# Routed tiles in a new order, and the second layer's head of group 0 placed among the last of them

## The edit

1. The routed tiles are numbered step by step instead of expert by expert: first the first 128 tokens of each of the 8 experts, then the next 128 of each, leaving out tiles that hold nothing. Tokens of group 0 then lie in tiles 0 to 31, those of group 1 in tiles 0 to 63. Where a token's row stands is worked out in six VectorE operations placed among tiles 4 to 9; before it was four ahead of the first tile.
2. The head of group 0 is taken from phase 3 and given to phase 2, piece by piece at fixed tiles from 42 on, with the first half of group 1's gather, scaling and sum at the end. The functions of the head move into a class `Head` with the same operations. The second half of group 1 moves into the body of group 0, behind the first work of that body.
3. The loops over 8 tiles on ScalarE, VectorE, GpSimd and SyncE are written out for all 72 tiles, and the copies of token numbers on GpSimd go. The rings are smaller: 6 gathered tiles instead of 8, 3 result buffers and 2 hidden buffers instead of 4, one PSUM bank each for `ph` and `py` instead of two. The load of `wd2` is in two halves, and its split stands behind the split of the first two tiles.

```diff
-        lambda: dve.scalar_tensor_tensor(col[:, :], pairs(if8), float(NK), tk[:, :], ALU.mult, ALU.add),
+        lambda: dve.scalar_tensor_tensor(col[:, :], tk[:, :], float(E), pairs(if8), ALU.mult, ALU.add),
+        lambda: dve.tensor_copy(k.step_of[:, kept, :].rearrange("p s k -> p (s k)"), tk[:, :]),
+        lambda: dve.tensor_copy(k.lane_of[:, kept, :].rearrange("p s k -> p (s k)"), lane[:, :]),
...
-                step(V.tensor_scalar(big["first"][:, :], po[:, 0, E:2 * E], float(P), None, ALU.mult))
+                step(V.tensor_copy(big["tiles_of"][:, :], po[:, 0, E:2 * E]))
...
+RX, RY, RH = 6, 3, 2
+class Head:
...
+        self.yg = big["xraw"][:, :, :].rearrange("p b (k d) -> p b k d", d=D)
+        self.xc = sb("xc", [P, SUB, D])
...
+    def gather(self, pool, g, h, b):
+        if h == 0 and b == 0:
+            for n in range(2):
+                reach_then(pool, self.y_in[n], 16 * 4 * g, self.passed("pool"))
+            pool.tensor_copy(self.places[:, :], self.big["place"][:, bass.ds(g * 2 * SUB, 2 * SUB)]).then_inc(
+                self.places_made, 1)
+        if b == 0:
+            reach_then(pool, self.combined, GATHER_HALVES * g + h, self.passed("pool"))
+            reach_then(pool, self.places_made, g + 1, self.passed("pool"))
+        tiles = min(NT, (g + 1) * (G // P) * E) if isinstance(g, int) else NT
+        for k in range(2):
+            at = 2 * (2 * h + b) + k
+            pool.indirect_dma_start(self.yg[:, b, k, :], None, self.A["y"][0:tiles * P, :], bass.IndirectOffsetOnAxis(
+                ap=self.places[:, at:at + 1], axis=0)).then_inc(self.y_in[b], 16)
...
-    RX, R4 = UNROLL, 4
+    R4 = 4
+    NQ = PIECES * TURNS
+    HEAD_PIECES = -(-W1_BLK // P1W)
...
+        draw = [a[:, :, :].rearrange("p b d -> p (b d)") for a in (big["xraw"], head.xc)]
+        half = [slice(n * E * D // 2, (n + 1) * E * D // 2) for n in range(2)]
...
+        pg = [m.pb(f"pg{i}", [P, G]) for i in range(2)]
+        px = [m.pb(f"px{i}", [P, G]) for i in range(2)]
+        ph, py = (m.pb(n, [P, G]) for n in ("ph", "py"))
...
+                def store(n):
+                    sp.wait_ge(y_taken, n + 1)
+                    sp.dma_start(A["y"][n * P:(n + 1) * P, :], yb[:, n % RY, :]).then_inc(y_stored[n % RY], 16)
+                def load_piece(q):
+                    reach(sp, piece_lo, q - PIECES + 1)
+                    sp.dma_start(stage[:, q % PIECES, :], A["w1"][:, q * P1W:(q + 1) * P1W]).then_inc(piece_in[q % PIECES], 16)
+                for n in range(2):
+                    sp.dma_start(draw[n], A["wd2"][:, half[n]]).then_inc(down_in, 16)
                 for q in range(PIECES):
-                    load_piece(q, q)
-                over_turns(sp, body)
-                for n in range(R4):
-                    sp.wait_ge(y_stored[n], 16 * NT // R4)
+                    load_piece(q)
+                sp.dma_start(head.idx, A["idx1"].partition_broadcast(P)).then_inc(head.idx_in, 16)
+                sp.wait_ge(down_lo, 2)
+                head.load(sp, 0)
+                for n in range(NT + 2):
+                    if n >= 2:
+                        store(n - 2)
+                    if n % 2 == 1 and n // 2 + PIECES < NQ:
+                        load_piece(n // 2 + PIECES)
+                    if n == 52:
+                        head.store_x1(sp, 0)
+                    if n == 56:
+                        head.load(sp, 1)
...
+                    if n == 51:
+                        head.turn_x(pe, 0)
+                    if n == 53:
+                        pe.wait_ge(piece_lo, HEAD_PIECES)
+                        head.adapters(pe, 0)
+                    if n == 56:
+                        head.project(pe, 0, 0, 1)
+                    if n == 57:
+                        head.project(pe, 0, 1, 2)
+                    if n == 60:
+                        head.router(pe, 0, 0)
+                    if n == 61:
+                        head.lora_a(pe, 0, 0, 0)
+                    if n == 62:
+                        head.turn_logits(pe, 0)
+                    if n == 64:
+                        head.lora_a(pe, 0, 0, 1)
...
+                split_x(0)
+                split_x(1)
+                act.wait_ge(down_in, 32)
+                for n in range(2):
+                    nc.scalar.copy(dwh[:, half[n]], draw[n]).then_inc(down_hi, 1)
                 act.wait_ge(hid_zero, 1)
-                over_turns(act, body)
+                for n in range(NT + 2):
+                    if n < NT:
+                        silu(n)
+                    if n + 2 < NT:
+                        split_x(n + 2)
+                    if 1 <= n <= NT:
+                        split_hidden(n - 1)
+                    if n == 42:
+                        head.scale(nc.scalar, 0, 0)
+                    if n == 49:
+                        head.scale(nc.scalar, 0, 1)
+                    if n == 52:
+                        head.split_x_hi(nc.scalar, 0)
+                    if n == 54:
+                        head.split_adapters_hi(nc.scalar, 0)
+                    if n == 58:
+                        head.split_y_hi(nc.scalar, 0, 0)
+                    if n == 61:
+                        head.take_logits(nc.scalar, 0)
+                    if n == 62:
+                        head.split_ua_hi(nc.scalar, 0, 0)
+                    if n == 63:
+                        head.copy_logits(nc.scalar, 0)
+                    if n == 65:
+                        head.split_ua_hi(nc.scalar, 0, 1)
+                    if n == 67:
+                        head.route_exp(nc.scalar, 0)
+                head.scale(nc.scalar, 1, 0)
...
+                def place(part):
+                    expert, step, lane = (big[n][:, :, :].rearrange("p s k -> p (s k)") for n in ("expert", "step_of", "lane_of"))
+                    reach(dve, placed, part)
+                    if part == 0:
+                        V.tensor_tensor(own[:, :, :], per_expert(cf_iota), per_pair(expert), ALU.is_lt).then_inc(placed, 1)
+                    if part == 1:
+                        V.tensor_tensor(own[:, :, :], own[:, :, :], per_pair(step), ALU.add).then_inc(placed, 1)
+                    if part == 2:
+                        V.tensor_tensor(own[:, :, :], own[:, :, :], per_expert(big["tiles_of"][:, :]), ALU.min).then_inc(placed, 1)
+                    if part == 3:
+                        V.reduce_sum(start[:, :], own[:, :, :], X).then_inc(placed, 1)
+                    if part == 4:
+                        V.tensor_scalar(start[:, :], start[:, :], float(P), None, ALU.mult).then_inc(placed, 1)
+                    if part == 5:
+                        V.tensor_tensor(big["place"][:, :], start[:, :], lane, ALU.add).then_inc(placed, 1)
...
+                split_x(0)
+                split_x(1)
+                for n in range(2):
+                    dve.wait_ge(down_hi, n + 1)
+                    V.tensor_tensor(dwl[:, half[n]], draw[n], dwh[:, half[n]], ALU.subtract).then_inc(down_lo, 1)
+                for n in range(NT + 2):
+                    if n < NT:
+                        hidden(n)
+                    if n + 2 < NT:
+                        split_x(n + 2)
+                    if n >= 2:
+                        take_y(n - 2)
+                    if 1 <= n <= NT:
+                        split_hidden(n - 1)
+                    if 4 <= n < 10:
+                        place(n - 4)
+                    if n == 11:
+                        head.make_mask(V)
+                        dve.wait_ge(head.mask_made, 1)
+                    if n == 20:
+                        dve.wait_ge(piece_lo, HEAD_PIECES)
+                        head.prepare(V)
+                    if n == 43:
+                        head.combine(V, 0, 0)
+                    if n == 50:
+                        head.combine(V, 0, 1)
+                    if n == 52:
+                        head.split_x_lo(V, 0)
+                    if n == 54:
+                        head.mask_adapters(V, 0)
+                    if n == 55:
+                        head.split_adapters_lo(V, 0)
+                    if n == 58:
+                        head.split_y_lo(V, 0, 0)
+                    if n == 62:
+                        head.split_ua_lo(V, 0, 0)
+                    if n == 63:
+                        head.route_part(V, 0, 0, 1)
+                    if n == 64:
+                        head.route_part(V, 0, 1, 1 + SUB)
+                    if n == 65:
+                        head.route_part(V, 0, 1 + SUB, EXP1)
+                    if n == 66:
+                        head.route_part(V, 0, EXP1, MASKS1)
+                    if n == 68:
+                        head.route_part(V, 0, MASKS1, CUT1)
+                head.combine(V, 1, 0)
...
+                def gather_x(n):
+                    reach(pool, x_turned, n - RX + 1)
+                    reach(pool, x_in[n % RX], 16 * (n // RX))
```

(122 more changed lines are left out.)

589 lines of the change are left out of this document (279 added, 310 removed).

## The computation

```python
def layer0_ffn(x, Wr, Wg, Wu, Wd):              # D 256, I 176, E 8, top 2, 4096 tokens
    probs = softmax(x @ Wr)
    w, idx = top_k(probs, 2); w = w / sum(w)
    h = silu(einsum('bsh,ehi->besi', x, Wg)) * einsum('bsh,ehi->besi', x, Wu)
    y = einsum('besi,eih->besh', h, Wd)
    return einsum('bse,besh->bsh', combine(w, idx), y)

def layer1_cond(x, W, A, Bm, scalings, idx):     # per batch row one adapter of rank 16
    return x @ W.T + s_b * ((x @ A[idx].T) @ Bm[idx].T)

def layer1_ffn(x, gate_w, ...):                  # hidden 704, 8 LoRA experts, top 2
    topw, sel = top_k(x @ gate_w.T, 2)
    topw = softmax(topw, axis=1)                 # over the 32 tokens of the row
    # shared up, gate and down projections, plus LoRA of the chosen experts
    ...

x = x + layer0_ffn(layer0_cond(x, ...), ...)
x = x + layer1_ffn(layer1_cond(x, ...), ...)     # x is (128, 32, 256)
```

## The kernel as it stood

| | before |
|---|---|
| time, median of 3 runs (lowest to highest) | 1269.45 us (1268.57 to 1270.15) |
| profiled execution: time, span | 1269.02 us, 1267.2 us |
| PE (TensorE matmul) busy | 1162.5 us, 92% |
| DVE (VectorE) busy | 700.3 us, 55% |
| ACT (ScalarE) busy | 442.5 us, 35% |
| POOL (GpSimd) busy | 436.5 us, 34% |
| mean granted TensorE clock | 0.961 |

### Its profile

One profiled execution on the slowest core, in us unless ns is written; L12 is line 12 of the kernel. 1 busy time (PEld: TensorE's weight loads), 2 busy tenths in 40 slices (PEclk: granted clock), 3 DMA queues, 4 the chain that ended last, 5 costly groups with the idle time before them and its releaser, 6 DMA issues. The chain is left out here.

```text
span 1267.2 us, 18534 instructions
## 1 busy us (share of the span) xinstructions
PE 1162.5 (92%) x5842; PEld 947.9 (75%) x5842; DVE 700.3 (55%) x1533; ACT 442.5 (35%) x871; POOL 436.5 (34%) x454
## 2 busy tenths in 40 slices
PE   6999999999999994699994468999999999999997
PEld 4787878787877773699994346787878787878776
DVE  4436363535444365566663246667676758575653
ACT  4332323232322321344442134343443434352421
POOL 0223132222223230677761234343334343422232
PEclk9999999999999996699997679999999999999999
DMA  5010110000001000455552211121202020201010
GB/s 206 0 48 15 38 31 24 27 25 25 25 25 30 19 13 17 132 150 152 152 148 79 67 62 38 34 67 34 68 29 70 25 74 25 72 20 34 1 34 17
DMA packets 52234, 68.22 MB, mean 54 GB/s; under 512 B 5820, under 2 KB 44498, under 8 KB 52050
## 3 DMA queue, kind: packets, MB, share of 16 engines
q1 hardware_dynamic: 45649, 49.65, 12.2%
q0 software_dynamic: 6528, 17.83, 5.2%
HBM read 45.45 MB, written 22.02 MB: 53 GB/s over the span
## 5 line engine op out<-in xcount | busy, mean ns | idle before, releaser
L825 POOL TENSOR_TENSOR p_hl<-p_s,p_hh 128x512 fp32r<-128x512 f32 x64 | 84.1, 1314 | 350.8 <-ACT p_hh L583 350.8
L674 DVE TENSOR_TENSOR p_s<-p_s,p_pair 128x512 f32<-128x512 f32 x64 | 43.9, 686 | 151.2 <-ACT p_s L578 150.1
L1822 POOL TENSOR_TENSOR p_cl<-p_s,p_ch 128x512 fp32r<-128x512 f32 (+1 forms) x48 | 68.5, 1427 | 169.1 <-ACT p_ch L1536 169.0
L578 ACT ACTIVATE p_s<-p_pair 128x512 f32<-128x512 f32 x64 | 38.3, 598 | 233.7 <-PE p_pair L108 233.7
L1682 DVE TENSOR_TENSOR p_s<-p_s,p_pair 128x512 f32<-128x512 f32 (+1 forms) x96 | 65.2, 684 | 93.6 <-ACT p_s L1531 90.3
L1822 POOL TENSOR_TENSOR p_ml<-p_mx,p_mh 128x512 fp32r<-128x512 f32 (+1 forms) x48 | 66.4, 1386 | 111.7 <-ACT p_mh L1541 111.7
L106 PE MATMUL p_pair<-w_xl,w_wh 128*128 128x512 f32 x256 | 102.3, 400 | 0.1
L107 PE MATMUL p_pair<-w_xh,w_wl 128*128 128x512 f32 x256 | 101.1, 395 | 0.0
L108 PE MATMUL p_pair<-w_xh,w_wh 128*128 128x512 f32 x256 | 101.1, 395 | 0.0
L1531 ACT ACTIVATE p_s<-p_pair 128x512 f32<-128x512 f32 (+1 forms) x96 | 57.2, 596 | 107.1 <-PE p_pair L108 106.5
L1843 POOL DMA_INDIRECT w_xraw<-y,p_places x64 | 65.9, 1030 | 77.7 <-DVE p_xc L1637 64.5
(11 more groups left out here) (321 smaller groups left out, 3229.6 us busy)
## 6 DMA issues: line engine op xcount, KB each, us to landing
y<-p_yb SPq DMA_DIRECT2D x72, 128.0 KB, 2.2
p_stage<-w SPq DMA_DIRECT2D x36, 121.5 KB, 2.4
w_xraw<-xT SPq DMA_DIRECT2D x8, 512.0 KB, 3.9
h<-p_rows SPq DMA_DIRECT2D x8, 512.0 KB, 3.2
p_xc<-x SPq DMA_DIRECT2D x8, 512.0 KB, 4.4
x<-p_xc SPq DMA_DIRECT2D x8, 512.0 KB, 3.0
p_yo<-x SPq DMA_DIRECT2D x8, 512.0 KB, 3.9
out<-p_yo SPq DMA_DIRECT2D x8, 512.0 KB, 3.0
```

The lines of the kernel that those rows point to most:

```text
L578: nc.scalar.activation(s[:, c % 2, :], pair[c % 2][0][:, :], ACT.Silu).then_inc(s_done, 1)
L674: nc.vector.tensor_tensor(s[:, c % 2, :], s[:, c % 2, :], pair[c % 2][1][:, :], ALU.mult).then_inc(h_done, 1)
L825: nc.gpsimd.tensor_tensor(hl[:, c % RING, :], s[:, c % 2, :], hh[:, c % RING, :], ALU.subtract).then_inc(h_lo, 1)
L1822: nc.gpsimd.tensor_tensor(out, a, b, ALU.subtract).then_inc(sem, 1)
```

## Expected

TensorE is full among the routed tiles (156.91 of 158 us) and starves behind them for 61 us. The first spread comes 36.5 us earlier, less 3.5 given back: 33 us, so 1236.5 us, range 1229 to 1246.

## Timing with the edit

The kernel now needs 1.7% less time.

The changed kernel takes 1247.66 us (median of 4 runs, 1246.49 to 1249.76) against 1269.53 us for the one before, now with a fourth run (1268.57 to 1270.15): the ratio is 0.983, with a 95% interval of 0.9818 to 0.9842. That is 22 us less, where 33 were forecast, and 1.7 us above the forecast range. The profiled execution took 1246.59 us, its span is 1244.8 us.

The account below looks back on a forecast made before the run.

Parts of the forecast that it names:

- the head's matmuls would lengthen the tiles by their own 10.5 us: Routed tiles: 40 of 512 columns at 0.23 us each at full clock, plus the transposes, lengthen them by about 10.5 us.
- slips among the tiles would be 5 us: Routed tiles: sums, splits and routing come in whole pieces into engines with limited idle time; an estimated 5 us more.
- 1 us at most for the start of phase 2, the rings and the order of tiles together: Start of phase 2, smaller rings and order of tiles should not matter: 1 us at most.
- Exp among the tiles' Silu: Routed tiles: the table load for Exp falls among them, counted within the 5 us of slips.
- The share of idle time, a third on VectorE: Routed tiles: VectorE's idle share is only a third, given as a reason for the 5 us of slips.
- the way to the other side: Some 20 inserted pieces block in-order engines, each remaining tile loses over 1 us, clock falls: 40 us, 1276 us; slower 0.02.
- the first spread would come 9.0 us behind the tiles: Behind the tiles: barrier 2.7 us, then spread 6.3 us behind the first base; at 706.5 against 743.1, 36.5 us earlier.
- the later second half of group 1 would give 3.5 us back: First body: group 1's second half is summed later, so group 2's gather and scaling come 3 to 4 us later.

## Looking back

### Why the gain came, and why it was two thirds of the forecast

**The main cause.** The change took 22 us off because the head of the second layer's first group, which had stood alone behind the routed tiles and kept TensorE waiting or at half clock for much of 61 us, now runs where TensorE, VectorE and ScalarE have other work. No engine was full in that stretch before the change:

```profile
682.00:743.00 61.00, 18.47 (x68) 13.04 (x68) 15.29 (x45) 13.23 (x26) 15.76 (x19) 0.64 0.21 64
```

TensorE's matmuls were busy for 18.5 us of the 61, VectorE for 15.3, ScalarE for 13.2 and GpSimd for 15.8, at a granted clock of 0.64. The time from the tiles' last matmul to the first spread (the first matmul of group 0's body that spreads the tokens' expert choices over columns) fell from 61.2 to 6.1 us. With the head put back behind the tiles, the last wait for stores on SyncE as before, and all else as changed, the kernel took 1278.1 us: 30 us more than the changed kernel, 8.8 more than the one before. So the overlap is worth 30 us, and the new order of the tiles, the written-out programs, the smaller rings, the load of x at the start of the tiles and the later second half of group 1 together cost 8.8 us that it has to carry. The Trainium skill (Perfetto Trace Analysis, Optimization Strategy) says that stretches with different most-contended engines may gain by being interleaved. This case is a near one: a stretch with a full TensorE took in one that no engine filled, and gained 30 us.

**That the head's matmuls would lengthen the tiles by their own 10.5 us at full clock: right, but for one stretch of the clock.** The granted clock was 1.00 (2.4 GHz) among the tiles with the head, but for 3.4 us at 0.50 (1.2 GHz) behind the longest wait; the head alone had run much at 0.50. The 40 wide matmuls follow each other at 0.23 us, a few at up to 0.27, and from start to start without waits all of the head's take 11.7 us, 0.8 of them from that stretch at 0.50.

**That slips among the tiles would be 5 us: wrong, 16 us, and this is the step that failed.** The tiles' end moved by 26.3 us, 10.5 of it the matmuls as forecast. By place, with 0.6 us won behind the last turned tile:

- 2.4 us at the first two tiles. 512 KB of x for the head were loaded right there, beside the first gathers of tile rows:

```profile
524.59 0.38 SPq L912 DMA_DIRECT2D w_h_xc<-x  x1
...
529.12 0.44 PE L1158 MATMUL p_px<-w_ident_f,p_xg 128*128 128x128 f32 x2 [2.15 <-DMA p_xg<-h,w_tile_tokens]
```

  TensorE waits 2.15 us for rows of the fifth tile that before the change were there in time. Only a part of this is the load's: GpSimd issues that gather at 523.64 us instead of 522.34, and takes 1.79 us over it instead of 0.99, which it also does in the run that has the load later. With that load at tile 12, and the other losses out too, the second tile stood 2.8 us behind the first instead of 4.9; as the first stood 1.8 us later in that run, what the load cost in time is not settled. The Trainium skill (DMA: Bandwidth & Descriptors, Issuing engines are not separate DMA queues) says that transfers of all issuing engines share the same DMA engines and interleave. This trace fits that, as the load is SyncE's and the gather GpSimd's: the gather's packets start 1.9 us behind its issue, and 0.7 us in the run with the load later. The forecast had 1 us at most for the start of phase 2, the rings and the order of tiles together; with the head put back, where the load still stands at the start, the tiles end 2.6 us later than before.
- 9.1 us from there to tile 51, 1.2 of them ahead of tile 39, where no matmul, scaling or sum of the head stands yet. ScalarE stood in front of its two scalings of group 0's gathered rows for 1.1 and 2.7 us because the gathered rows had not landed, then worked 1.7 us on each. In a tile of 2.13 us it has 0.6 us of idle time between the split and the next activation, and everything behind it is in order, so TensorE waited 1.5, 0.5 and 3.1 us, and behind the last of these its granted clock was 0.50 for 3.4 us. Issuing the gathers together and earlier gave 5.2 us back by the trace, and the kernel took 1244.2 us; with the scalings and sums also cut into pieces of about 0.4 and 0.7 us it was another 1.8 by the trace (1242.5 us, whose interval overlaps that of 1244.2).
- 4.9 us behind that. TensorE is idle there for 3.2 us more than over the same tiles before, in waits of up to 0.9 us; the rest is not taken apart. One of the waits stands behind two table loads on ScalarE:

```profile
693.71 1.28 ACT L1015 ACT_TABLE_LOAD   x1
695.00 0.31 ACT L1015 ACTIVATE w_h_vr<-w_h_vr 128x128 f32<-128x128 f32 x1
695.33 1.28 ACT L1242 ACT_TABLE_LOAD   x1
...
698.38 0.39 PE L105 MATMUL p_py<-m_ml,p_hh 128*128 x1 [0.90 <-DVE p_hl L1299]
```

  Exp among the tiles' Silu takes two table loads of 1.28 us. The forecast named this and had it in its 5 us. The Trainium skill (ScalarE: Activation LUTs, What ACT_TABLE_LOAD costs) gives about 1283 ns for each, which the trace confirms, and about 1380 ns of drain with it, which the trace doesn't show: each load starts 0.02 us behind the operation before it, and its activation 0.01 us behind the load. That the loads cause this wait is read from the order of the rows; these 4.9 us were not tried by a run, and the same spacing of the tiles stands in every run that has the head there.

The share of idle time, a third on VectorE, was the wrong thing to estimate from. The idle time lies in parts of some 0.6 us between the links of the chain from activation to hidden product to split: pieces of 0.43 us on ScalarE went in with the tiles still 2.13 us apart, and pieces of 1.7 us did not. And a busy share says nothing of a wait for a transfer, here 1.1 and 2.7 us. What the forecast named as the way to the other side, over 1 us lost at every remaining tile and a fallen clock, came about in small: some 0.4 us at each of the 33 tiles from 39 on (12.8 us), and 3.4 us at half clock.

**That the first spread would come 9.0 us behind the tiles: 6.1 us, better.** The forecast had 2.7 us for leaving the block and 6.3 from the first matmul behind it to the spread. They took 2.1 and 4.0: the first twelve matmuls ran at 0.23 us, as assumed, and the wait for the copy of the turned choices was 0.67 us, where 7.75 had been before.

**That the later second half of group 1 would give 3.5 us back: right in mechanism, 5.3 us in size.** The sum was placed behind six VectorE operations of the body; the gather of group 2 may start only when it is done, and ScalarE stands in order in front of that group's scaling. The wait of TensorE grew from 4.1 to 9.4 us. With scaling and sum back in their usual places it was 4.1 us again, the stretch from the first spread to the turning of group 2's rows took 85.0 us instead of 90.8, and the kernel took 1244.4 us. That the stretch is only 3.8 us longer than before the change, near the forecast's number, is because 2.0 us were won elsewhere in it.

**What the forecast did not see at all: 2.5 us in the groups behind the first body, which the change does not touch.** Their period is 64.85 us instead of 64.43, with no wait in it: some of the same matmuls take longer (389 ns became 395, shown in the last section), and others are a little shorter.

**Together.** With early gathers, small pieces, the old places in the first body and the later load, the kernel took 1236.5 us (ratio 0.9732, 0.9709 to 0.9754), which is the time that was forecast for the change. That the two numbers are the same is in part luck: in that run the tiles end 3.1 us later than forecast and the groups behind the first body are 3.6 us longer, and the first spread and the first body make up for it. The forecast had the mechanism and the size of the moved work right; it missed what the placement of the pieces costs, and the longer matmuls.

### What to carry to other kernels

Work moved beside a full engine costs its own time there, and then whatever its waits do to the helpers: for each piece given to an in-order engine, ask first whether its data will have landed when the engine comes to it, and second whether the piece is shorter than the idle time between two links of the chain that it stands in (not whether the engine has idle time on average). Issue gathers for such work well ahead. Whether loads beside the first tiles cost time is not settled here. And where an operation is moved later to let others pass, look at what it releases: here a sum that came some us later held a gather, a scaling, and then TensorE for 5 us more.

### What the runs showed of the hardware that I had not expected

The same matmul, 128x512 fp32 columns against 128x128, took 6 ns longer after a change that touched neither the operation nor its number. Durations (min/median/max in ns) of the products that read `uh`, before and after:

```profile
L107 PE MATMUL p_pair<-p_uh,w_wl x192: 387/389/398, 749.6 to 1242.7; 128*128 128x512 f32 x192
L108 PE MATMUL p_pair<-p_uh,w_wh x192: 388/389/398, 749.9 to 1243.0; 128*128 128x512 f32 x192
```

```profile
L106 PE MATMUL p_pair<-p_uh,w_wl x192: 392/395/403, 718.4 to 1220.4; 128*128 128x512 f32 x192
L107 PE MATMUL p_pair<-p_uh,w_wh x192: 392/395/399, 718.6 to 1220.7; 128*128 128x512 f32 x192
```

That is 6 ns of 389. Other products of the same groups became shorter (count, then busy us and mean ns, over the four groups from the turning of group 3's rows to that of group 7's, before and after):

```profile
L108 PE MATMUL p_pf<-w_wh,p_mh 128*128 128x256 f32 x80 | 22.6, 282 | 0.0
```

```profile
L107 PE MATMUL w_pf<-w_wh,p_mh 128*128 128x256 f32 x80 | 22.3, 279 | 0.0
```

Together the groups of 64.43 us became 0.42 us longer each, which in the trace builds up little by little along such products and not in a wait; every run of the changed kernel and its variants shows 64.84 to 64.86 us from group 3 on. Smaller rings and new buffers may have put the operands in other places of SBUF; whether that is the cause was not tried.

With the head put back, GpSimd left the block of the tiles 9.0 us behind the last matmul when it was the last to wait, with stores that had landed by some 687 us, and 3.0 us when SyncE waited in its place; the times were 1283.7 and 1278.1 us. Why is open. The Trainium skill (Runtime: NRT & Kernel Launch, Instruction fetch mechanics) says that a taken branch out of the fetched window stalls the engine until its target is fetched; no run here can tell whether that is the cause.
